# Spectral-mixing kernel: the stage of units written in another order, with a fifth bank for its second layer

## The chip, the cores and the metric

The kernel runs on the 8 cores of one Trainium2 chip. All cores run the same program on different images. The time is device microseconds of the slowest core, as the median of several runs.

## The reference

The input is 16 images of 32 x 32 pixels with 384 channels. Two residual blocks follow each other; what matters here is the first.

```
x = x + L0(groupnorm(x))
x = x + L1(groupnorm(x))

L0:  h   = (relu(x @ w_pw1)) ** 2 * scale + bias          # 384 -> 768 channels
     f   = rfft2(h)                                       # 32 x 17 frequencies, complex
     f   = 8 blocks of 96 channels each
     o1  = relu(f (complex) @ w1 + b1)                    # layer one, per block
     o2  = softshrink(o1 (complex) @ w2 + b2, 0.01)       # layer two, per block
     y   = irfft2(o2) + h
     out = y @ w_pw2                                      # 768 -> 384
L1:  conv 384 -> 16, four resized 3x3 convolutions weighted by a gate
     (top 2 of 4, from the mean of the image), conv 16 -> 384
```

## The kernel before

Each core works on six images, one after the other: four whose means it needs for the gate, and its own two. Images are counted b = 0 to 5. An image's work is a long list that is written out by hand for each engine in turn; five engines run their lists side by side and meet only at semaphores. There is no scheduler: the order in the text is the order on the engine.

For one image TensorE does, in order: the products of the first pointwise layer (`pw1`, L547 to L549) with the forward transforms of the first half of the channels (`transform`, L558) and the inverse transforms of the image before between them; then the stage of units; then the output products (`pw2`, L633 to L635), which go straight from the frequencies to the 384 channels.

The stage of units is what is changed. The eight blocks of 96 channels go in four pairs (`PAIRS`), and a pair goes through in two units, u even with 256 of the 544 frequencies and u odd with 288. A block's complex result has 192 rows, more than the 128 rows of a product. So layer one of a unit is two products over the full array, one per block (`layer1_x`, L580), and one that takes the remaining 64 rows of both blocks side by side, each in a half of the array (`layer1_y`, L590). ScalarE turns each into hidden values with bias and relu (`hidden`, L890), from two PSUM banks used in turn (banks 6 and 7). Layer two does the same for the unit before: four products from the full rows, two blocks by real and imaginary part (`layer2_x`, L603), into four banks, and four that add the remaining 64 rows (`layer2_y`, L613). VectorE then drains each of the four banks with two instructions (`shrunk`, L1045 and L1049, numbered n = 4u + i), which are the soft threshold; only then may layer two of the next unit write that bank.

The forward transforms of the second half of the channels, six groups (tiles 3 to 5, each with even and odd rows), run between the units. A transform writes banks 4 and 5; ScalarE copies one of them (`fold_copy`, L877), VectorE makes sum and difference (`fold`, L1020 and L1022), then VectorE (`fold_even`) or GpSimd (`fold_odd`) spreads them into the spectrum. The next transform waits for the fold. A tile has 128 channels and a block 96, so the fourth block of each half (blocks 3 and 7) is put together from pieces of three tiles, which SP moves by DMA (`move_spectrum`); after layer two the pieces go back by DMA (`move_last`). The results are split into a high and a low part, `mixed_hi` on ScalarE (L897) and `mixed_lo` on GpSimd (L1440), which the output products read.

The unit loop on TensorE, and the wait that ties layer two to VectorE:

```
for u in range(UNITS + 1):
    for group in group_of(u, -1) if u > 0 else ():
        transform(b, *group)
...
    if not last:
        layer1_x(b, u, 0)
        layer1_x(b, u, 1)
    for i in range(4) if u > 0 else ():
        layer2_x(b, u - 1, i)
    for group in group_of(u, 0):
        transform(b, *group)
...
    if not last:
        layer1_y(b, u)
```

VectorE's list holds, between the drains and folds, the statistics of the image before (`bn_x1`, `aggregate`, `within`, `variance`), whose result the next load of the input buffer waits for; in image 4 the gate's small steps, and in image 5 the normalized input of the convolution (`conv1`) of the core's first own image.

Of the kernel before, what the change touches and what calls it, by code (L numbers as in the profile page):

```python
# [32 lines left out]
PAIRS = ((0, 1), (3, 2), (4, 7), (5, 6))  # L33
# [140 lines left out]
def build(nc, x, w_pw1, star, mlp1_in, mlp2_in, w_pw2, c1w, c1b, clw, clb, c2, gate_w, gate_b, tables, stencils, out, at):  # L174
    with ExitStack() as ctx:
# [8 lines left out]
        front_bank, l2_bank, col_bank, l1_bank, small_bank = bank[0:2], bank[0:4], bank[4:6], bank[6:8], bank[4]  # L184
        pw2_bank = bank[6:8] + bank[5:6] + bank[0:4] + bank[6:8]
# [171 lines left out]
        def group_of(u, late):  # L357

            g = 2 * HT + 2 * u + late
            return [divmod(g, 2)] if g < 4 * HT else []  # L360
# [35 lines left out]
        def splits_of(v):  # L396

            half = v % 2
            if v < 4:
                return [(k, half) for k in range(HT)] if v >= 2 else []  # L400
            return [(tile_of(kb), half) for kb in PAIRS[v // 2] if kb % HB != HT]
# [14 lines left out]
        def c1_bank(j, half):  # L416
            return (bank[4:6], bank[2:4])[j][half]
# [26 lines left out]
        def _(sp):  # L444
# [52 lines left out]
            for b in range(NI):  # L497
# [6 lines left out]
                move_spectrum(b, 0)  # L504
                move_spectrum(b, 1)
# [3 lines left out]
                for tile in range(2, 2 * HT):  # L509
                    move_spectrum(b, tile)  # L510
# [17 lines left out]
        def _(pe):  # L528
# [65 lines left out]
            def layer2_x(b, v, i):  # L594
# [4 lines left out]
                if v > 0:  # L599
                    pe.wait_ge(soft_sb, 4 * UNITS * b + 4 * (v - 1) + i + 1)  # L600
                elif i < 2:
                    pe.wait_ge(relu_sb, 2 * NT * (b + 1) - (1, 0)[i])
                mm(l2_bank[i][0:BS, 0:hi - lo], w2x[:, kb, part * BS:(part + 1) * BS], mid[:, v % 2, i % 2, 0:hi - lo],  # L603
                   start=True, stop=False)

            def layer2_y(b, v):
# [3 lines left out]
                for i in range(4):  # L610
                    kb, half, part = item(4 * v + i)
                    rows_ = slice(i % 2 * YB, (i % 2 + 1) * YB)
                    mm(l2_bank[i][0:BS, 0:hi - lo], w2y[rows_, v // 2, part * BS:(part + 1) * BS], mid[rows_, v % 2, 2, 0:hi - lo],  # L613
                       start=False, stop=True).then_inc(l2_ps, 1)

            def bias_through():
# [3 lines left out]
                for k in range(2 * HT):  # L620
                    t = mm(bank[5][:, 0:C], bias_rows[:, k].rearrange("p f r n -> p (f r n)"), w_pw2_in[:, k, :],
# [3 lines left out]
            def pw2_half(b, i, m):  # L625

                if m == 1:
                    pe.wait_ge(mix_sb, SPLITS * (b + 1))
# [10 lines left out]
            def pw2(b):  # L639
                pe.wait_ge(mix_sb, SPLITS * b + SPLITS // 2)  # L640
# [4 lines left out]
                if b == NI - 1:  # L645
                    pe.wait_ge(taps_sb, TAPS)
                elif b > 0:
                    pe.wait_ge(var2, b)
                ahead = 7
                for i in range(ahead):  # L650
                    if i >= 3:
# [67 lines left out]
            def pool_images():  # L719
                pe.wait_ge(pool_in_ready, NGATE)  # L720
                for k in range(KC):
                    i = mm(col_bank[0][0:R, 0:NGATE], c1w_sb[:, k, 0:R], pool_in[:, k, :], start=(k == 0), stop=(k == KC - 1))
# [816 lines left out]
```

## Time and profile before

| | |
|---|---|
| median of 3 runs | 922.55 us (921.02 to 923.18) |
| profiled execution | 923.26 us, span of its slowest core 921.5 us (all cores 914.2 to 921.5) |
| TensorE busy | 840.8 us, 91% of the span |
| VectorE, GpSimd, ScalarE busy | 541.3, 273.3, 257.9 us (59%, 30%, 28%) |
| chain of work that ended last | TensorE 73%, VectorE 17%, DMA 3%, nothing over 2% else |

The profile is that of the slowest core, core 7. A row of the timeline names start and length in microseconds, engine, line and operation, output <- inputs, the shape and the number of instructions that it merges; in brackets stands how long the engine was idle before it and who released it. A product in full precision is recorded as two instructions. Lengths of merged products overlap their successors, so the time a group takes is read from its start to the next start. In a table by windows each row is a stretch: its bounds, its length, and for TensorE, its weight loads, VectorE, ScalarE and GpSimd the busy time with the number of instructions, then the granted clock of TensorE as a share of its full level, the busy share of the DMA engines and what they moved.

### The profile page before, as it was taken

How to read it: one execution, taken by the hardware profiler on the slowest of the kernel's cores; microseconds unless marked ns; L12 is line 12 of the kernel's file. 1: busy time of each engine (PE TensorE's matmuls, PEld its weight loads, DVE VectorE, ACT ScalarE, POOL GpSimd, SP SyncE). 2: the span in 40 equal slices, each digit the busy share in tenths (PEclk: the TensorE clock that was granted, in tenths of full speed). 3: DMA queues.
4: the chain of work that ended last, by engine and by line, in shares of the span. 5: the costliest groups of instructions: out<-in, count | busy, mean ns of one | idle time of the engine just before them, and what ended most of it. 6: DMA issues, size and time to landing. Idle time of an engine off the chain costs nothing.

```text
span 921.5 us, 12808 instructions; the slowest of 8 cores (914.2 to 921.5 us)
## 1 busy us (share of the span) xinstructions
PE 840.8 (91%) x4862; PEld 680.7 (74%) x4862; DVE 541.3 (59%) x1300; ACT 257.9 (28%) x494; POOL 273.3 (30%) x407
## 2 busy tenths in 40 slices
PE   0969999998999998999998999998999998999987
PEld 0867559996559996559996659997657997657963
DVE  4464556277666276666276665376766458663364
ACT  2233231332231332241332231232231332233111
POOL 0351261242151243152243142144142044243000
PEclk9998999999999999999999999999999999999987
DMA  9410100102010102010102010102010100030003
GB/s 231 89 63 19 25 20 2 68 7 87 21 29 2 68 7 87 22 28 1 69 8 86 22 28 1 69 7 87 21 29 1 69 1 19 19 96 11 7 1 137
DMA packets 20000, 38.39 MB, mean 42 GB/s; under 512 B 8516, under 2 KB 9604, under 8 KB 19812
## 3 DMA queue, kind: packets, MB, share of 16 engines
q1 hardware_dynamic: 19940, 37.58, 14.1%
q8 instruction: 39, 0.64, 0.3%
q14 instruction: 21, 0.17, 0.1%
HBM read 24.39 MB, written 3.15 MB: 30 GB/s over the span
## 4 chain that ended last, share of the span: by engine, by line
PE 73%; DVE 17%; DMA 3%; issue 2%; POOL 2%; ACT 1%; SPq 0%; DVEq 0%; ACTq 0%; POOLq 0%
PE bank L603 7%; PE bank L633 6%; PE bank L558 6%; PE bank L634 6%; PE bank L635 6%; PE bank L580 6%; PE bank L547 5%; PE bank L549 5%; PE bank L548 5%; PE bank L590 4%; PE bank L685 3%; PE bank L613 3%; DVE mix_soft L1045 3%; DVE mix_soft L1049 3%; PE bank L708 3%
## 5 line engine op out<-in xcount | busy, mean ns | idle before, releaser
L1426 POOL TENSOR_TENSOR hid<-hid 128x384 f32<-128x384 f32 x96 | 85.8, 894 | 225.8 <-ACT hid L864 225.8
L1440 POOL TENSOR_TENSOR mix_lo<-mix_soft,mix_hi 128x512 fp32r<-128x512 f32 (+1 forms) x72 | 97.4, 1374 | 145.5 <-ACT mix_hi L897 145.5
L603 PE MATMUL bank<-mid,w2x 128*96 128x256 f32 (+1 forms) x384 | 108.5, 407 | 14.3 <-DVE mix_soft L1049 11.9
L580 PE MATMUL bank<-spec,w 96*128 96x256 f32 (+1 forms) x384 | 107.1, 422 | 11.2 <-DMA spec<-spec 7.8
L633 PE MATMUL bank<-w_pw_hi,mix_hi 128*128 128x384 f32 (+1 forms) x324 | 110.5, 341 | 0.3 <-DVE gate_sb L1182 0.3
L547 PE MATMUL bank<-w_pw_hi,xn_hi 128*128 128x384 f32 x288 | 102.0, 354 | 8.9 <-DVE xn_lo L1118 8.9
L634 PE MATMUL bank<-w_pw_lo,mix_hi 128*128 128x384 f32 (+1 forms) x324 | 109.0, 336 | 0.0
L635 PE MATMUL bank<-w_pw_hi,mix_lo 128*128 128x384 f32 (+1 forms) x324 | 108.9, 336 | 0.0
L558 PE MATMUL bank<-tab,hid 128*128 128x136 f32 x576 | 82.3, 287 | 21.8 <-DVE mix L1022 14.3
L603 PEld LDWEIGHTS bank<-mid,w2x 128*96 128x96 f32 x384 | 59.5, 166 | 56.0 <-issue 38.4
L558 PEld LDWEIGHTS bank<-tab,hid 128*128 128x128 f32 x576 | 74.5, 192 | 35.6 <-issue 23.7
L1045 DVE SCALAR_TENSOR_TENSOR mix_soft<-bank,above_at,spec 96x256 f32<-96x256 f32 (+1 forms) x144 | 70.5, 489 | 49.6 <-PE bank L613 49.5
L580 PEld LDWEIGHTS bank<-spec,w 96*128 96x128 f32 x384 | 73.0, 200 | 36.0 <-issue 22.9
L548 PE MATMUL bank<-w_pw_lo,xn_hi 128*128 128x384 f32 x288 | 97.9, 340 | 0.0
L549 PE MATMUL bank<-w_pw_hi,xn_lo 128*128 128x384 f32 x288 | 97.8, 340 | 0.0
L1010 DVE TENSOR_TENSOR hid<-hid 128x384 f32<-128x384 f32 x48 | 27.8, 580 | 99.3 <-POOL hid L1426 99.3
L864 ACT ACTIVATE hid<-bank 128x384 f32<-128x384 f32 x96 | 47.3, 492 | 134.3 <-PE bank L549 134.3
L437 POOL TENSOR_TENSOR spec<-mix 128x136 f32<-128x136 f32 x72 | 34.0, 493 | 141.4 <-DVE mix L1022 141.4
L1049 DVE SCALAR_TENSOR_TENSOR mix_soft<-bank,below_at,mix_soft 96x256 f32<-96x256 f32 (+1 forms) x144 | 71.5, 497 | 5.1
L890 ACT ACTIVATE mid<-bank,bias1x 128x256 f32<-128x256 f32 (+1 forms) x96 | 46.9, 488 | 96.6 <-PE bank L580 96.6
L1020 DVE TENSOR_TENSOR mix<-bank,mix 128x272 f32<-128x272 f32 x72 | 31.3, 434 | 68.2 <-ACT mix L877 67.5
L547 PEld LDWEIGHTS bank<-w_pw_hi,xn_hi 128*128 128x128 f32 x288 | 55.0, 191 | 9.9 <-issue 8.2
(168 smaller groups left out, 1328.2 us busy)
## 6 DMA issues: line engine op xcount, KB each, us to landing
xin<-in_x SPq DMA_DIRECT2D x33, 512.0 KB, 5.9
spec<-spec SPq DMA_DIRECT2D x36, 136.0 KB, 2.3
mix_soft<-last_soft SPq DMA_DIRECT2D x36, 72.0 KB, 2.0
mix_soft<-last_soft SPq DMA_DIRECT2D x36, 64.0 KB, 2.0
x_last<-in_x SPq DMA_DIRECT2D x3, 512.0 KB, 6.5
out<-xin SPq DMA_DIRECT2D x6, 256.0 KB, 2.3
out<-x_last SPq DMA_DIRECT2D x6, 256.0 KB, 2.3
hid<-in_w_pw SPq DMA_DIRECT2D x3, 384.0 KB, 13.8
```

What stands on the lines that cost most here:

```text
L547: mm(o, hi, w_pw1_hi[:, k, cols], start=(k == 0), stop=False)
L548: mm(o, hi, w_pw1_lo[:, k, cols], start=False, stop=False)
L549: i = mm(o, xn_lo[:, k, t], w_pw1_hi[:, k, cols], start=False, stop=(k == KC - 1))
L558: i = mm(fold_banks(b, tile, parity)[t // 2][:, t % 2 * 2 * NFOLD:(t % 2 + 1) * 2 * NFOLD], hid_m[m][:, 2 * t + 1 - parity, j * P:(j + 1) ...
L580: t = mm(o, w1[:, kb, r, 0:P], spec[:, slot(kb), r, lo:hi], start=(r == 0), stop=(r == 1))
L603: mm(l2_bank[i][0:BS, 0:hi - lo], w2x[:, kb, part * BS:(part + 1) * BS], mid[:, v % 2, i % 2, 0:hi - lo], start=True, stop=False)
L633: mm(o, hi, w_pw2_hi[:, k, :], start=(k == 0), stop=False)
L634: mm(o, hi, w_pw2_lo[:, k, :], start=False, stop=False)
L635: t = mm(o, lo, w_pw2_hi[:, k, :], start=False, stop=(k == 2 * HT - 1))
L1045: v.scalar_tensor_tensor(into, z, above_at[:, kb, part:part + 1], spec[:, slot(kb), part, lo:hi].rearrange("p (f n) -> p f n", n=H), ALU.m ...
L1049: v.scalar_tensor_tensor(into, z, below_at[:, kb, part:part + 1], into, ALU.min, ALU.add).then_inc(soft_sb, 1)
L1440: g.tensor_tensor(half_of(mix_lo[tile], half), half_of(mix_soft[tile], half), half_of(mix_hi[:, tile], half), ALU.subtract).then_inc(mix_s ...
```

## The change

In the stage of units TensorE's order becomes layer1_x, layer1_y, a transform, layer2_x, layer2_y, and at the head of units 2 to 4 another transform; all six transforms move to a place later. ScalarE and VectorE follow: a unit's three activations stand together, VectorE drains one bank of the unit, folds a transform, and drains the other three, and the statistics of the image before are dealt out over units 0 to 3. From product 16 on (the second half of the units) layer two takes five banks in turn instead of four, the fifth being bank 5, which is free when the last transform is folded. The pairs change so that blocks 4 and 5 go before 7 and 6. The output products get another order of banks to match, and wait for each half of the frequencies apart. The small products of the gate and of the means share bank 4, the gate's steps come one unit later, and the convolution of image 5 moves from the head of unit 7 to behind the last layer2_x. The load of the next image stands behind the moves of tiles 2 and 3 in SP's queue. Nothing that is computed changes.

```diff
-PAIRS = ((0, 1), (3, 2), (4, 7), (5, 6))
+PAIRS = ((0, 1), (3, 2), (4, 5), (7, 6))
...
-        front_bank, l2_bank, col_bank, l1_bank, small_bank = bank[0:2], bank[0:4], bank[4:6], bank[6:8], bank[4]
-        pw2_bank = bank[6:8] + bank[5:6] + bank[0:4] + bank[6:8]
+        front_bank, l2_bank, col_bank, l1_bank, small_bank = bank[0:2], bank[0:4] + bank[5:6], bank[4:6], bank[6:8], bank[4]
+        pw2_bank = bank[6:8] + bank[0:4] + bank[5:8]
...
+        def group_of(u, beside):
+            g = 2 * HT + 2 * (u - 1) - 1 + beside
+            return [divmod(g, 2)] if 2 * HT <= g < 4 * HT and u < UNITS else []
+        def l2_at(n):
+            return n % 4 if n < 16 else (n - 16 + 4) % 5
+        def freed_by(n):
+            return max((m for m in range(n) if l2_at(m) == l2_at(n)), default=-1)
...
-                move_spectrum(b, 0)
-                move_spectrum(b, 1)
+                for tile in range(HT + 1):
+                    move_spectrum(b, tile)
                 if more and b > 0:
                     sp.wait_ge(bn2, 2 * KC * b)
                     load(b + 1, xin, x_front)
...
-                if m == 1:
-                    pe.wait_ge(mix_sb, SPLITS * (b + 1))
+                pe.wait_ge(mix_sb, SPLITS * b + HT * (2 * m + (1 if 2 * i < SPLIT[0][1] // H else 2)))
...
@@ TensorE, iteration
-                    for group in group_of(u, -1) if u > 0 else ():
+                    for group in group_of(u, 0):
                         transform(b, *group)
-                    if own >= 0 and u == 7:
-                        conv1(own, 0)
-                        conv1(own, 1)
                     if not last:
                         layer1_x(b, u, 0)
                         layer1_x(b, u, 1)
+                        layer1_y(b, u)
+                    for group in group_of(u, 1):
+                        transform(b, *group)
                     for i in range(4) if u > 0 else ():
                         layer2_x(b, u - 1, i)
-                    for group in group_of(u, 0):
-                        transform(b, *group)
                     if not tail and u == 5:
                         bias_through()
-                    if not last:
-                        layer1_y(b, u)
+                    if own >= 0 and last:
+                        conv1(own, 0)
+                        pe.wait_ge(soft_sb, 4 * UNITS * b + 4 * (UNITS - 1))
+                        conv1(own, 1)
...
@@ VectorE, iteration
-                    for n in range(4 * (u - 2), 4 * (u - 1)) if u >= 2 else ():
+                    if u >= 2:
+                        shrunk(b, 4 * (u - 2))
+                    for group in group_of(u, 0):
+                        fold(b, *group)
+                    for n in range(4 * (u - 2) + 1, 4 * (u - 1)) if u >= 2 else ():
                         shrunk(b, n)
...
+                    for group in group_of(u, 1):
+                        fold(b, *group)
+                        fold_even(b, group[0])
+                    if tail:
+                        if 1 <= u <= 3:
+                            bn_x1(b - 1, 2 + u)
+                        if u == 3:
+                            aggregate(b - 1, bn2, mv2)
```

TensorE's list, units 0 to 2 of image 1, before (line 580 is layer1_x, 590 layer1_y, 603 layer2_x, 613 layer2_y, 558 a transform):

```order
L580 MATMUL bank<-spec,w 128x256 x4
L558 MATMUL bank<-tab,hid 128x136 x4
L590 MATMUL bank<-spec,w 64x256 x4
L558 MATMUL bank<-tab,hid 128x136 x4
L580 MATMUL bank<-spec,w 128x288 x4
L603 MATMUL bank<-mid,w2x 96x256 x4
L558 MATMUL bank<-tab,hid 128x136 x4
L590 MATMUL bank<-spec,w 64x288 x4
L613 MATMUL bank<-mid,w2y 96x256 x4
L558 MATMUL bank<-tab,hid 128x136 x4
L580 MATMUL bank<-spec,w 128x256 x4
L603 MATMUL bank<-mid,w2x 96x288 x4
```

The same place now (584 is layer1_x, 594 layer1_y, 610 layer2_x, 620 layer2_y, 562 a transform):

```order
L584 MATMUL bank<-spec,w 128x256 x4
L594 MATMUL bank<-spec,w 64x256 x4
L584 MATMUL bank<-spec,w 128x288 x4
L594 MATMUL bank<-spec,w 64x288 x4
L562 MATMUL bank<-tab,hid 128x136 x4
L610 MATMUL bank<-mid,w2x 96x256 x4
L620 MATMUL bank<-mid,w2y 96x256 x4
L562 MATMUL bank<-tab,hid 128x136 x4
L584 MATMUL bank<-spec,w 128x256 x4
L594 MATMUL bank<-spec,w 64x256 x4
L562 MATMUL bank<-tab,hid 128x136 x4
L610 MATMUL bank<-mid,w2x 96x288 x4
```

The two transforms of units 0 and 1 are behind the layer-one products of both units now, and the half-array products of layer one stand between full ones.

TensorE's list, unit 6 of image 1, before, with the banks and with the semaphores each row waits for (`mid_sb` is ScalarE's activations, `soft_sb` VectorE's drains, `spec_moved` the pieces of a block):

```order
L580 MATMUL bank6<-spec,w1 128x256 [waits mid_sb,spec_sb_odd,spec_sb_even]
L580 MATMUL bank7<-spec,w1 128x256 [waits mid_sb,spec_sb_odd,spec_sb_even]
L603 MATMUL bank0<-mid,w2x 96x288 [waits soft_sb,mid_sb]
L603 MATMUL bank1<-mid,w2x 96x288 [waits soft_sb,mid_sb]
L603 MATMUL bank2<-mid,w2x 96x288 [waits soft_sb,mid_sb]
L603 MATMUL bank3<-mid,w2x 96x288 [waits soft_sb,mid_sb]
L590 MATMUL bank6<-spec,w1 64x256 [waits mid_sb]
```

And now:

```order
L584 MATMUL bank6<-spec,w1 128x256 [waits spec_moved_1_1,spec_moved_1_2,spec_moved_1_0,mid_sb,spec_sb_odd,spec_sb_even]
L584 MATMUL bank7<-spec,w1 128x256 [waits mid_sb,spec_sb_odd,spec_sb_even]
L594 MATMUL bank6<-spec,w1 64x256 [waits mid_sb]
L610 MATMUL bank3<-mid,w2x 96x288 [waits soft_sb,mid_sb]
L610 MATMUL bank5<-mid,w2x 96x288 [waits soft_sb,mid_sb]
L610 MATMUL bank0<-mid,w2x 96x288 [waits soft_sb,mid_sb]
L610 MATMUL bank1<-mid,w2x 96x288 [waits soft_sb,mid_sb]
```

Layer one's half-array products reuse bank 6 behind one product pair, layer two has banks 0 to 3 and 5, and the wait for moved pieces, which stood in unit 4, stands here.

VectorE's list of image 1, from the end of unit 1 (1045 and 1049 are a drain, 1020 and 1022 a fold), before:

```order
L1033 TENSOR_SCALAR spec<-spec,small 128x1
L1045 SCALAR_TENSOR_TENSOR mix_soft_56<-bank,above_at,spec 96x8x32
L1049 SCALAR_TENSOR_TENSOR mix_soft_56<-bank,below_at,mix_soft_56 96x8x32
L1045 SCALAR_TENSOR_TENSOR mix_soft_57<-bank,above_at,spec 96x8x32
L1049 SCALAR_TENSOR_TENSOR mix_soft_57<-bank,below_at,mix_soft_57 96x8x32
```

And now (1049 and 1053 are a drain, 1024 and 1026 a fold, 1075 a piece of the statistics):

```order
L1037 TENSOR_SCALAR spec<-spec,small 128x1
L1075 BN_STATS stat<-xin 128x6
L1049 SCALAR_TENSOR_TENSOR mix_soft_56<-bank,above_at,spec 96x8x32
L1053 SCALAR_TENSOR_TENSOR mix_soft_56<-bank,below_at,mix_soft_56 96x8x32
L1024 TENSOR_TENSOR mix<-bank,mix 128x272
L1026 TENSOR_TENSOR mix<-bank,mix 128x272
L1049 SCALAR_TENSOR_TENSOR mix_soft_57<-bank,above_at,spec 96x8x32
L1053 SCALAR_TENSOR_TENSOR mix_soft_57<-bank,below_at,mix_soft_57 96x8x32
```

A fold now stands between the first drain of the unit and the second, and a piece of the statistics behind the fold before it.

## Rows read from the trace of the kernel before

**Rows 1.** By windows: the units of images 0, 1, 2, 4 and 5.
```profile
68.00:137.02 69.02, 64.98 (x316) 40.87 (x316) 35.98 (x93) 22.20 (x46) 24.16 (x37) 0.93 0.09 21
211.27:275.32 64.05, 56.97 (x309) 35.88 (x308) 41.58 (x106) 20.22 (x41) 21.84 (x36) 1.00 0.16 47
349.56:415.31 65.75, 58.67 (x309) 36.90 (x309) 41.57 (x106) 20.22 (x41) 21.83 (x36) 0.97 0.16 46
...
629.57:697.35 67.78, 60.20 (x320) 37.90 (x319) 43.10 (x116) 20.41 (x42) 22.46 (x37) 0.95 0.16 45
772.38:841.14 68.76, 61.90 (x321) 37.93 (x320) 44.11 (x112) 23.22 (x47) 23.48 (x36) 1.00 0.16 44
```

**Rows 2.** By windows: the stretch between the units of images 1 and 2.
```profile
275.32:349.56 74.24, 74.24 (x486) 72.95 (x485) 42.95 (x98) 19.67 (x36) 22.29 (x32) 1.00 0.08 26
```

**Rows 3.** Timeline of TensorE, units 1 to 3 of image 1.
```profile
218.73 1.17 PE L558 MATMUL bank<-tab,hid 128*128 128x136 f32 x8 [2.02 <-DVE mix L1022]
219.74 2.10 PE L580 MATMUL bank<-spec,w 96*128 96x288 f32 x8
221.68 1.89 PE L603 MATMUL bank<-mid,w2x 128*96 128x256 f32 x8
223.41 1.09 PE L558 MATMUL bank<-tab,hid 128*128 128x136 f32 x8
224.43 1.19 PE L590 MATMUL bank<-spec,w 96*64 96x288 f32 x8
225.55 1.11 PE L613 MATMUL bank<-mid,w2y 64*96 64x256 f32 x8
226.58 1.19 PE L558 MATMUL bank<-tab,hid 128*128 128x136 f32 x8
227.62 1.89 PE L580 MATMUL bank<-spec,w 96*128 96x256 f32 x8
229.34 2.42 PE L603 MATMUL bank<-mid,w2x 128*96 128x288 f32 x8
...
232.98 1.08 PE L590 MATMUL bank<-spec,w 96*64 96x256 f32 x8
233.99 1.22 PE L613 MATMUL bank<-mid,w2y 64*96 64x288 f32 x8
235.14 1.19 PE L558 MATMUL bank<-tab,hid 128*128 128x136 f32 x8
```

**Rows 4.** Timeline of TensorE ahead of the units: a transform among full-array products.
```profile
192.74 1.09 PE L558 MATMUL bank<-tab,hid 128*128 128x136 f32 x8
193.66 1.05 PE L708 MATMUL bank<-tab,spec 128*128 128x128 f32 x8
```

**Rows 5.** Timeline of ScalarE: the first activation of unit 2.
```profile
228.68 0.47 ACT L890 ACTIVATE mid<-bank,bias1x 128x256 f32<-128x256 f32 x1 [0.41 <-PE bank L580]
```

**Rows 6.** Timelines of TensorE and VectorE at the last layer two of image 1.
```profile
268.98 1.11 PE L613 MATMUL bank<-mid,w2y 64*96 64x256 f32 x8
...
274.18 1.21 PE L613 MATMUL bank<-mid,w2y 64*96 64x288 f32 x8
...
269.69 0.48 DVE L1045 SCALAR_TENSOR_TENSOR mix_soft<-bank,above_at,spec 96x256 f32<-96x256 f32 x1 [2.55 <-PE bank L613]
...
272.93 0.48 DVE L1049 SCALAR_TENSOR_TENSOR mix_soft<-bank,below_at,mix_soft 96x256 f32<-96x256 f32 x1
```

**Rows 7.** The page: GpSimd's low parts, and the DMA of moved pieces to landing.
```profile
L1440 POOL TENSOR_TENSOR mix_lo<-mix_soft,mix_hi 128x512 fp32r<-128x512 f32 (+1 forms) x72 | 97.4, 1374 | 145.5 <-ACT mix_hi L897 145.5
...
mix_soft<-last_soft SPq DMA_DIRECT2D x36, 72.0 KB, 2.0
```

**Rows 8.** Timelines: bias products of image 0, convolution and shifted copies of image 5.
```profile
112.80 4.03 PE L621 MATMUL bank<-xn_place,bias_rows 128*128 128x384 f32 x12
...
824.69 5.39 PE L742 MATMUL bank<-xn_place,c1w_sb 128*96 128x512 f32 x12
...
835.32 1.34 ACT L915 ACTIVATE xn_place<-bank,c1b_sb 32x512 f32<-32x512 f32 x2
```

More of the change, by code:

```diff
@@ L396, in splits_of @@
         def splits_of(v):
[L398 to L401, printed above, removed]
+            return [(HT * (v // 4) + k, v % 2) for k in range(HT)] if v % 4 >= 2 else []
         def soft_done(v):
@@ L416, in c1_bank @@
         def c1_bank(j, half):
-            return (bank[4:6], bank[2:4])[j][half]
+            return ((bank[4], bank[0]), bank[2:4])[j][half]
         def shift_of(s, half):
@@ L508, in _ @@
                     load(b + 1, xin, x_front)
-                for tile in range(2, 2 * HT):
+                for tile in range(HT + 1, 2 * HT):
                     move_spectrum(b, tile)
@@ L955, in iteration @@
                 for u in range(UNITS + 1):
-                    for group in group_of(u, -1) if u > 0 else ():
+                    for group in group_of(u, 0):
                         fold_copy(b, *group)
@@ L960, in iteration @@
                         hidden(b, u, 1)
-                    if u >= 5:
+                        hidden(b, u, 2)
+                    for group in group_of(u, 1):
+                        fold_copy(b, *group)
+                    if u in (5, 6):
                         mixed_hi(b, u - 3)
-                    for group in group_of(u, 0):
-                        fold_copy(b, *group)
-                    if u < UNITS:
-                        hidden(b, u, 2)
                     if not tail and 1 <= u <= 2 * HT:
                         w_pw2_upper(u - 1)
-                    if b == NGATE and u == UNITS:
-                        gate_exp()
-                    if own >= 0 and u == 7:
-                        shifted(own, 0)
-                        shifted(own, 1)
+                if own >= 0:
+                    shifted(own, 0)
+                    shifted(own, 1)
+                if b == NGATE:
+                    gate_exp()
                 mixed_hi(b, UNITS - 2)
@@ L1325, in iteration @@
                                 pool_means(b - 1)
-                    if own >= 0 and u == 7:
-                        clear_borders(own)
-                        unshifted(own, 0)
-                        unshifted(own, 1)
-                for n in range(4 * (UNITS - 1), 4 * UNITS):
+                shrunk(b, 4 * (UNITS - 1))
+                if own >= 0:
+                    clear_borders(own)
+                    unshifted(own, 0)
+                    unshifted(own, 1)
+                if b == NGATE:
+                    gate_order()
+                for n in range(4 * (UNITS - 1) + 1, 4 * UNITS):
                     shrunk(b, n)
                 if b == NGATE:
+                    gate_mask()
                     gate_softmax()
@@ L1466, in iteration @@
                     fold_odd(b, tile)
-                for u in range(5, UNITS + 1):
-                    if tail and u == 6:
-                        rstd(b - 1, var2, rstd2)
-                    mixed_lo(b, u - 3)
-                    if not tail:
-                        for k in range(2 * HT * (u - 5) // 4, 2 * HT * (u - 4) // 4):
-                            w_pw2_rest(k)
+                mixed_lo(b, 2)
+                mixed_lo(b, 3)
+                if tail:
+                    rstd(b - 1, var2, rstd2)
+                else:
+                    for k in range(2 * HT):
+                        w_pw2_rest(k)
                 mixed_lo(b, UNITS - 2)
```

94 lines of the change are left out of this document (39 added, 55 removed).

## The prediction

> **What bounds the kernel now.** I read the lengths of the stages first, then TensorE's instructions in order of time inside one of them, then VectorE, ScalarE and GpSimd at the places where TensorE waits. The profiled execution took 923.26 us, 0.71 more than the median of the runs shown, 922.55. Each of the six images passes a stage of units and then a stretch of other products. In that stretch TensorE is busy without a gap, 74.24 of 74.24 us at full clock [rows 2], and the three stretches after images 0, 2 and 3 read alike; nothing is to be had there. In the units of image 1 it is busy 56.97 of 64.05 us [rows 1], and even that hides waiting, since products that wait for their banks inside one merged row count as busy. So the stage is worth its length minus the time that its products need when nothing holds them.
>
> I call the full-array products of layer one L1x (L580), the half-array ones L1y (L590), those of layer two L2x (L603) and L2y (L613), the forward transform T (L558). Unhindered lengths are read from start to start [rows 3]. Even units (256 columns): L1x 227.62 to 229.34, 1.72; L2x 221.68 to 223.41, 1.73; L1y 232.98 to 233.99, 1.01; L2y 225.55 to 226.58, 1.03. Odd units (288 columns): L1x 219.74 to 221.68, 1.94, and L2x, as wide, the same; L1y 224.43 to 225.55, 1.12; L2y 233.99 to 235.14, 1.15. Four units of each: 4 x 5.49 + 4 x 6.15 = 46.56 us. T takes 0.92 among full products (192.74 to 193.66 [rows 4]), but 1.02 in front of L1y (223.41 to 224.43) and 1.04 behind L2y (226.58 to 227.62 [rows 3]): an edge between full-array and half-array work costs about 0.10. Six T without edges are 5.52, the two group means 0.4 (an estimate for two products of 3 columns).
>
> Image 1 has 11 runs of half-array work today, so 22 edges, 2.3 us: 46.56 + 5.52 + 0.4 + 2.3 = 54.8. The stage takes 64.05; 9.3 us are waiting. The rows show where: T waits for VectorE's fold of the group before it, 2.02 idle ahead of 218.73 [rows 3]; behind the last unit's L2y at 268.98 TensorE could start the last L2x at 270.01 and the last L2y 2.1 later, but that one starts at 274.18, 2.1 lost to VectorE draining four banks [rows 6]; and L2x waits some tenths in most units for the same.
>
> **The change, part by part.**
>
> *Order.* L1y goes right behind L1x, ahead of L2x, and each T goes behind L1y. The T waits vanish: the first T of the units comes 6.2 us after the stage's start (1.72 + 1.01 + 1.94 + 1.12 and four edges), where today it comes behind one L1x, and between one T and the next lie at least 2.8 us of other products (L1x, L1y, an edge), while the statistics that keep VectorE from the fold are spread over the next units.
>
> *L2x against VectorE.* The first of a unit's four drains starts 0.71 behind L2y (268.98 to 269.69), and the four end 3.72 later, at 273.41 [rows 6]: 0.93 each. Today only L1x lies between L2y and the next L2x, so its third and fourth product wait. Now L1x and L1y lie between, 1.03 + 1.82 + 1.11 = 4.0 us behind L2y's start, and from unit 4 on a fifth bank means that the fourth product needs only the third drain, 0.71 + 3 x 0.93 = 3.5. No wait. Two places remain. In unit 4 a fold stands between the drains: I take 0.2. The last L2x has no L1x in front: its fourth product needs the third drain of unit 6, 3.5 and 0.18 for the signal (274.18 less a product of 0.49 and an edge, against 273.41), and would start at 1.03 + 0.10 + 1.5 = 2.63: 1.05. New waits 1.25.
>
> *L1y against ScalarE.* This wait the new order adds: L1y reuses the bank of the unit's first L1x. Its activation runs from 228.68 to 229.15 [rows 5], and L1y would start at 229.34, where L2x starts today [rows 3]: 0.19 to spare for the signal, more in odd units. I take nothing; bound: 0 to 0.2 in each of 48 units, 0 to 9.6 us, and L2x and then VectorE would queue behind it.
>
> *Edges.* 16 runs of half-array work instead of 11, so 32 edges: 3.3 us, 1.0 more per image. Bound: nothing (five boundaries of L1y to L2y go away, whose price no row separates) to 0.25 per edge, 2.5; I take 0.10, which the T rows give. The Trainium skill, TensorEngine Tiling (Array Packing), Key Properties, says that a change of tiling mode drains the engine, which speaks against this change; the T rows agree in kind. With the unhidden 398 cycles at 2.4 GHz of TensorE: Matmul & The Clock Gate, Single matmul latency, from the same Trainium skill, as an estimate for an edge, 0.17, the sum would be 0.7 per image longer, 4 us in all.
>
> *Pairs.* Block 7, whose spectrum needs pieces moved by DMA, goes from unit 4 to unit 6, so its wait goes. Tiles 3 to 5 now all finish in units 6 and 7, and their pieces, ScalarE's copies and GpSimd's subtractions come last. The drain that the last pieces wait for ends 2.5 us after the output products begin (1.15 of L2y back, 0.71 on, three drains); the pieces take 2.0 and their issue [rows 7], three copies and three subtractions at 1.37 [rows 7] follow: about 11 us in. The output products need them behind 99 products of 384 columns, at 2.4 GHz 0.16 each, an estimate of 16 us. Hidden with 5 to spare; without that cover each us late costs one.
>
> *SP's queue.* Tiles 2 and 3 now move ahead of the next image's load, tiles 4 and 5 behind it, and the load waits for statistics that end in unit 3. The tiles are needed in unit 6, the load behind the units: hidden, with 10 us or more. VectorE's moved statistics fill time in which it idles.
>
> **The sum.** Images 1 to 3: 46.56 + 5.52 + 0.4 + 3.3 + 1.25 = 57.0. Gains: 7.0 for image 1; 8.7 for images 2 and 3 (65.75 today at clock 0.97 against 64.05 at 1.00 [rows 1]: the 1.7 more are a dip of the clock to its lower level behind the T wait, which goes). Image 4 adds the gate's small products, 0.7: 57.7 of 67.78, 10.1. Image 5: its convolution of 5.4 [rows 8] moves whole and stands ahead of the last L2y; the third output product then waits for ScalarE's shifted copies, two in 1.34 [rows 8] and as many again, 0.9: 57.0 + 5.4 + 0.3 (its normalization) + 0.9 = 63.6 of 68.76, 5.2. Image 0 has no means, but 4.0 of bias products [rows 8], and starts at the lower clock behind a wait that stays (0.93 over 69.02 is 4.8 lost; I keep 3.6): 64.2, gain 4.8. Together 7.0 + 17.4 + 10.1 + 5.2 + 4.8 = 44.5: 923.26 - 44.5 = 878.8 profiled, **878** as a median. A measurement of this kernel can't tell less than 0.2%, 1.8 us, from no change.
>
> **The rivals.**
> - *L1y waits for ScalarE* by 0.2 each time: 888. For it, only 0.19 is spare; against it, the activation's recorded end lies ahead of the need.
> - *The clock still falls* in each of five images, 1.7 each: 886. For it, image 2 fell where image 1, with the same waits, did not [rows 1], so it hangs on little; against it, no wait near 2 us is left.
> - *Edges and the remaining waits cost nothing*: 6 x (1.0 + 1.25) less, 864.
> - *The waits only move*: VectorE is late with a fold or a drain, and L2x waits some tenths in each unit as today, 3 us per image: 896. Against it, VectorE is busy 41.58 of 64.05 us [rows 1].
> - *The other side: the late tiles.* If the pieces, copies and subtractions of tiles 3 to 5 come later than the second halves of the output need them, TensorE stands there. Spare are 5 us; to eat the gain they would have to be 5 + 44.5 / 6 = 12.4 us later than reckoned in each image; at 14 us, 932. Against it, pieces land in 2.0 [rows 7]; they would need a queue blocked by the load, which is long over.
>
> **How the numbers follow.** Forecast 0.69 (its own range 872 to 885), L1y 0.08, clock 0.07, nothing lost 0.07, waits moved 0.05, late tiles 0.04. The range, 864 to 893, takes in the first four and the upper bounds of the edges (9) and of L1y (9.6), one at a time. Slower 0.03 and same 0.01 come from the late tiles; faster is the rest, 0.96.
>
> **What would show it.** Right: stages of about 57 us in images 1 to 3 at clock 1.00, no idle time ahead of T or for the pieces, about 1 us ahead of the last L2x and nothing ahead of the others, and 74.2 still between the stages. Wrong: idle time ahead of L1y released by ScalarE; L2x held by VectorE in each unit; L1x or L1y much longer than 1.82 and 1.11 from start to start; TensorE idle in the second halves of the output, released by GpSimd.

## The result and the profile after

The changed kernel takes **885.39 us** (883.37 to 885.63) against 922.15 for the kernel before (921.02 to 923.18, run beside it): a ratio of 0.9597, 95% interval 0.9578 to 0.9615. The forecast was 878, with a range of 864 to 893: the gain is 36.8 us where 44.5 were forecast. The profiled execution took 885.4 us, its span is 883.6 on core 6. Some executions of any of these kernels run with the cores of one die, or of both, at a lower granted clock and take some per cent longer: no ratio uses them, and the copies one unit later, where nearly all ran so, have none. The stages of units, by windows of the changed kernel (start and end, length, busy time of TensorE, weight loads, VectorE, ScalarE and GpSimd, granted clock, DMA share, GB/s), in the order image 1, image 2, image 5, image 0, then the stretch behind image 1 and all that follows image 5:

```profile
207.62:264.44 56.82, 56.17 (x309) 35.76 (x309) 40.44 (x106) 17.97 (x37) 18.05 (x33) 1.00 0.18 47
338.69:395.51 56.82, 56.17 (x310) 35.76 (x309) 40.44 (x106) 17.97 (x37) 18.05 (x33) 1.00 0.20 47
733.22:800.50 67.28, 63.06 (x321) 38.59 (x320) 42.42 (x108) 17.75 (x37) 17.98 (x33) 0.97 0.18 42
66.46:133.36 66.90, 66.33 (x316) 40.94 (x316) 36.00 (x93) 19.89 (x42) 20.77 (x34) 0.90 0.07 17
264.44:338.69 74.25, 74.25 (x487) 72.96 (x485) 43.20 (x99) 21.90 (x40) 26.17 (x34) 1.00 0.12 31
800.50:883.60 83.10, 70.92 (x358) 54.04 (x356) 39.76 (x83) 18.33 (x33) 8.54 (x7) 0.89 0.12 43
```

Images 1 and 2 took 64.05 and 65.75 us [rows 1] and now take 56.82 each, and the dip of the clock in image 2 is gone; image 3 reads the same 56.82, image 4 57.35 instead of 67.78. Image 0 gained 2.1 us and image 5 1.5, each read from the slowest core; over all cores image 0 took 66.31 to 69.02 before and takes 64.97 to 68.40 now, image 5 68.76 to 70.46 before and 62.39 to 68.21 now. What TensorE waits for, summed over the span (total us, times, longest; left out are the two longest, at the start of the program, one of 0.3 ahead of image 4's output products, and those behind image 5's units):

```profile
PE bank L562 <- DVE mix L1026: 4.2, 3, 1.7
PE bank L594 <- ACT mid L895: 3.6, 1, 3.6
PE bank L584 <- ACT w2y L941: 3.4, 1, 3.4
PE bank L610 <- DVE last_soft L1053: 2.2, 12, 0.2
...
PE bank L610 <- DVE mix_soft L1053: 1.4, 6, 0.3
```

The three waits of the transform (L562) lie ahead of the units of image 0, at the start of the program. Inside the units no transform waits and no product waits for moved pieces. L2x (L610) waits at the end of an image only. One line is new: a single wait of L1y (L594) for ScalarE, 3.6 us. It lies in image 5, as the timelines of TensorE, ScalarE and SyncE's queue show:

```profile
773.19 1.99 PE L584 MATMUL bank<-spec,w 96*128 96x256 f32 x8
778.75 1.08 PE L594 MATMUL bank<-spec,w 96*64 96x256 f32 x8 [3.57 <-ACT mid L895]
779.77 3.85 PE L610 MATMUL bank<-mid,w2x 128*96 128x288 f32 x8
```

```profile
770.25 0.50 ACT L895 ACTIVATE mid<-bank,bias1y 128x288 f32<-128x288 f32 x1 [0.63 <-PE bank L594]
776.67 1.67 ACT L902 ACTIVATE mix_hi<-mix_soft 128x512 fp32r<-128x512 f32 x3 [5.92 <-DMA mix_soft<-last_soft]
778.25 0.82 ACT L895 ACTIVATE mid<-bank,bias1x 128x256 f32<-128x256 f32 x2
```

```profile
764.90 1.72 SPq L483 DMA_DIRECT2D x_last<-in_x  x3
766.66 29.22 SPq L498 DMA_DIRECT2D mix_soft<-last_soft  x9
```

L1x of unit 6 starts at 773.19 and needs an activation for L1y to follow. In ScalarE's program the copy of tiles 0 to 2 (L902) stands ahead of that activation, and this copy idles 5.92 us for pieces moved by DMA. In front of the pieces SyncE has issued the load of x_last, 1.5 MB, at 764.90. In images 0 to 4 no load stands between the last spectrum tile and the pieces. Behind the wait L2x takes 3.85 us from its start to its end, where the same product takes 2.18 in images 1 to 3: the clock has fallen to the lower of its levels, 1.2 of 2.4 GHz (granted clock 0.50 from 779.80 to 783.20).

How late the pieces come differs from core to core. The activation keeps L1y waiting on each of the eight, by 0.35 to 3.57 us, and image 5 takes 62.39 to 68.21 us; the clock dips in it on five of them. Core 6, whose rows these are, has the longest wait.

### The profile page after: what moved, and what is told of

Its sections match the earlier page's. It is cut to its first block, busy times and chain, and to the rows that moved or that the text cites. A ratio compares the mean times of both kernels' runs of the same rounds, so it can differ in the third digit from the quotient of the medians.

```text
span 883.6 us, 12839 instructions; the slowest of 8 cores (874.3 to 883.6 us)
## 1 busy us (share of the span) xinstructions
PE 834.2 (94%) x4862; PEld 676.9 (77%) x4862; DVE 537.8 (61%) x1300; ACT 257.5 (29%) x494; POOL 272.3 (31%) x407
## 4 chain that ended last, share of the span: by engine, by line
PE 87%; DVE 7%; DMA 2%; issue 1%; ACT 1%; SPq 1%; POOL 0%; DVEq 0%; ACTq 0%; POOLq 0%
PE bank L584 10%; PE bank L610 9%; PE bank L562 8%; PE bank L639 6%; PE bank L640 6%; PE bank L641 6%; PE bank L551 6%; PE bank L594 6%; PE bank L553 6%; PE bank L552 6%; PE bank L620 5%; PE bank L690 4%; PE bank L713 3%; PE bank L700 2%; PE bank L747 1%; DMA tab<-in_tables 1%
## 5 line engine op out<-in xcount | busy, mean ns | idle before, releaser
L1441 POOL TENSOR_TENSOR mix_lo<-mix_soft,mix_hi 128x512 fp32r<-128x512 f32 (+1 forms) x72 | 95.2, 1355 | 135.0 <-ACT mix_hi L902 135.0
L610 PE MATMUL bank<-mid,w2x 128*96 128x256 f32 (+1 forms) x384 | 104.9, 407 | 3.9 <-DVE last_soft L1053 2.2
L584 PE MATMUL bank<-spec,w 96*128 96x256 f32 (+1 forms) x384 | 102.2, 411 | 3.4 <-ACT w2y L941 3.4
L610 PEld LDWEIGHTS bank<-mid,w2x 128*96 128x96 f32 x384 | 58.2, 165 | 42.7 <-issue 23.5
L562 PEld LDWEIGHTS bank<-tab,hid 128*128 128x128 f32 x576 | 73.8, 191 | 20.1 <-issue 17.6
L562 PE MATMUL bank<-tab,hid 128*128 128x136 f32 x576 | 83.2, 288 | 4.2 <-DVE mix L1026 4.2
L639 PEld LDWEIGHTS bank<-w_pw_hi,mix_hi 128*128 128x128 f32 (+1 forms) x324 | 59.0, 182 | 5.1 <-issue 2.5
```

The costliest lines, as they stand in the source:

```text
L562: i = mm(fold_banks(b, tile, parity)[t // 2][:, t % 2 * 2 * NFOLD:(t % 2 + 1) * 2 * NFOLD], hid_m[m][:, 2 * t + 1 - parity, j * P:(j + 1) ...
L584: t = mm(o, w1[:, kb, r, 0:P], spec[:, slot(kb), r, lo:hi], start=(r == 0), stop=(r == 1))
L610: mm(l2_bank[l2_at(n)][0:BS, 0:hi - lo], w2x[:, kb, part * BS:(part + 1) * BS], mid[:, v % 2, i % 2, 0:hi - lo], start=True, stop=False)
L639: mm(o, hi, w_pw2_hi[:, k, :], start=(k == 0), stop=False)
L1441: g.tensor_tensor(half_of(mix_lo[tile], half), half_of(mix_soft[tile], half), half_of(mix_hi[:, tile], half), ALU.subtract).then_inc(mix_s ...
```

## The experiments

Each ratio is to the kernel before, run beside it. The first four start from the changed kernel. Those from the fifth on start from the first (878.92 us), since image 5's wait would hide what they change; only "L1y forward alone" starts from the kernel before, and the last from the one called "Together".

**The load behind the pieces.**

```diff
-                if not more:
-                    load(b, x_last, x_again)
                 for m in range(2):
                     move_last(b, m)
+                if not more:
+                    load(b, x_last, x_again)
```

> The changed kernel, but in image 5 SyncE issues the load of x_last behind the moves of the pieces instead of ahead of them. Theory: the 1.5 MB load stands ahead of the pieces in the queue of image 5, so ScalarE's copy of tile 0 idles 5.9 us, its activation for unit 6 comes late, L1y waits 3.6 and the clock falls for the next L2x (3.85 instead of 2.1). Without it the stage of image 5 takes about 62 us instead of 67.3 and the kernel about 880.5 us. Rival: the pieces are late because VectorE's drains end late; then the stage stays at 67 and the time at 885.

Measured: 878.92 us, ratio 0.9532 (0.9517 to 0.9547). The stage of image 5, by windows, and its unit 6 on TensorE and ScalarE:

```profile
734.75:796.72 61.97, 61.32 (x321) 37.72 (x320) 42.41 (x108) 17.85 (x37) 18.06 (x33) 1.00 0.08 20
```

```profile
774.72 1.99 PE L584 MATMUL bank<-spec,w 96*128 96x256 f32 x8
776.65 1.08 PE L594 MATMUL bank<-spec,w 96*64 96x256 f32 x8
777.66 2.18 PE L610 MATMUL bank<-mid,w2x 128*96 128x288 f32 x8
```

```profile
772.19 1.66 ACT L902 ACTIVATE mix_hi<-mix_soft 128x512 fp32r<-128x512 f32 x3
```

The copy no longer idles, the wait and the dip are gone, 67.28 has become 61.97, and the stage reads 61.97 on all eight cores. The three pieces of this copy (64 KB each) land 2.0 us after their issue, where it was 8.1 on core 6 and 5.7 on core 1. The theory holds and its rival falls.

**The copies one unit later.**

```diff
-                    if u in (5, 6):
-                        mixed_hi(b, u - 3)
+                    if u in (6, 7):
+                        mixed_hi(b, u - 4)
```

> The changed kernel, but ScalarE copies tiles 0 to 2 behind the activations of units 6 and 7 instead of 5 and 6, in every image. Theory: it is ScalarE's order that hands the late pieces of image 5 on to TensorE; the pieces land as late as before, but no activation stands behind them: the wait of 3.6 goes, about 880.5 us. Rival: the activation of unit 6 is late for another reason (its own products or VectorE): 885. If the output products then wait for GpSimd's subtractions at their start, more than 886.

No forecast time came true. L1y's wait for ScalarE is gone from the list on every core, so ScalarE's order did hand it on. But in each of images 1 to 5 a new wait for VectorE takes its place. In image 1 VectorE and then TensorE stand as follows:

```profile
268.10 0.29 DVE L1133 TENSOR_SCALAR pool_in<-mv,gst 128x3 f32<-128x3 f32 x1 [5.59 <-POOL gst L1450]
```

```profile
269.43 0.70 PE L610 MATMUL bank<-mid,w2x 128*96 128x288 f32 x2 [3.60 <-DVE last_soft L1053]
```

GpSimd's small power (L1450) stands in its program behind the six subtractions that follow these copies, VectorE waits for it ahead of the drains, and the last L2x waits for VectorE. That stage takes 61.75 us at a clock of 0.97. The executions took 928.59 to 1035.41 us. No core of any of them takes less than 902.3, and none of the changed kernel more than 883.8: the move costs.

**L1y back behind L2x**, in the changed kernel (ScalarE's activation of it moves behind the fold's copy; the edit is shown in short).

```diff
                         layer1_x(b, u, 1)
-                        layer1_y(b, u)
                     for group in group_of(u, 1):
                         transform(b, *group)
                     for i in range(4) if u > 0 else ():
                         layer2_x(b, u - 1, i)
+                    if not last:
+                        layer1_y(b, u)
```

> The changed kernel, with L1y put back behind L2x in every unit and ScalarE's activation of it behind the fold's copy; everything else of the change stays. Theory of the prediction: L1y ahead of L2x is what gives VectorE time; without it L2x of units 1 to 3 waits some 0.5 us each for its drains and the transforms for their folds, 3 us per image less some 1.2 of edges saved: 890 to 897 us. Rival: the fifth bank, the later transforms and the spread statistics suffice, and L1y ahead only costs its edges, about 1.2 us per image: 877 to 880 us.

Measured: 882.32 us, 0.9578 (0.9561 to 0.9595), between the two. The whole time misleads here: image 5 still has the load in front and loses less by it (65.90 us on the slowest core, 64.28 to 64.31 on the other seven). Images 1 to 3 tell: each takes 57.96 us at full clock, 1.14 more than 56.82, where 1.8 was the theory's. L2x waits again where units have transforms, as in image 1:

```profile
228.65 1.47 PE L610 MATMUL bank<-mid,w2x 128*96 128x256 f32 x6
230.44 0.64 PE L610 MATMUL bank<-mid,w2x 128*96 128x256 f32 x2 [0.33 <-DVE mix_soft L1057]
```

In units without transforms it does not wait, and there one unit costs 6.02 us (248.12 to 254.14 in its timeline) against 6.19 in the changed kernel (247.59 to 253.78): two edges less, 0.085 us each, net of the boundary of L1y to L2y that comes in for them. No transform waits in the units here, though the theory expected it, so L1y ahead is not what took those waits away.

**Four banks** for layer two (`l2_at` gives `n % 4`, the convolution of image 5 takes bank 5).

> The changed kernel with four banks for layer two throughout; the convolution of image 5 uses the bank left over. Theory of the prediction: with L1x and L1y ahead of L2x four drains end in time, so only the last L2x of an image loses, one drain of 0.93 us: about 5.4 us in all, 890 to 891 us. Rival: the fifth bank is what keeps L2x of units 4 to 7 free; then some 0.5 us more in each of 18 units, about 900 us.

Measured: 888.81 us, 0.9649 (0.9636 to 0.9663). Image 1 takes 57.73, 0.91 more, all of it at the last L2x, which begins later:

```profile
260.00 1.11 PE L620 MATMUL bank<-mid,w2y 64*96 64x256 f32 x8
261.91 0.70 PE L610 MATMUL bank<-mid,w2x 128*96 128x288 f32 x2 [0.81 <-DVE last_soft L1052]
```

The mechanism and its size per image are as expected, the rival falls. Over the kernel it is 3.4 us and not 5.4. Why is not shown; image 5, where the lateness of the pieces differs from core to core, takes 63.29 to 68.06 us here and 62.39 to 68.21 in the changed kernel.

**The signs earlier** (ScalarE's four sign changes of the weights between the activations of image 0, one behind each).

> The changed kernel with the load of x_last behind the pieces (878.9 us), and ScalarE turns the signs of the weights between the activations ahead of the transforms of image 0, not behind its fold copies. The wait of 3.40 us ahead of unit 0 falls to about 0.8 (GpSimd's spectrum of tile 1 is done some 2.6 us earlier). Theory: the stall is what lowers the clock for the first units, so the stretch at half clock shortens too: 871 to 874 us. Rival: the clock stays low as long as before, since the transforms ahead wait for VectorE anyway: 876 us.

Measured: 878.31 us, 0.9532 (0.9519 to 0.9546), no difference that can be told from 878.92. The wait fell from 3.40 to 2.4 us and is then one for VectorE's fold; the stretch at the lower clock is as long as before. A miss for the theory, and the rival's 2.6 us were too much: behind ScalarE stood another wait.

**The first transform of image 0 ahead of its first L1y**, as in the kernel before (it leaves its later place; the same on ScalarE and VectorE).

```diff
                         layer1_x(b, u, 1)
+                    if b == 0 and u == 0:
+                        transform(b, HT, 0)
+                    if not last:
                         layer1_y(b, u)
```

> The changed kernel with the load of x_last behind the pieces (878.9 us), and in image 0 alone the first transform of the units stands between the L1x and the L1y of unit 0, as in the kernel before, not in unit 1. Theory: two runs of half-array work right behind the first L1x hold the clock at its lower level (9.6 to 16 us from the start of the units now, 4.5 to 7.4 in the kernel before); with the transform there it rises some 5 us earlier and image 0 takes 2 to 3 us less: 876 us. Rival: the order has nothing to do with it: 879 us.

Measured: 874.05 us, 0.9486 (0.9473 to 0.95), 4.9 less than 878.92, where 3 were expected. In the changed kernel the start of the units of image 0 on TensorE reads

```profile
66.46 3.75 PE L584 MATMUL bank<-spec,w 96*128 96x256 f32 x8 [3.40 <-ACT w2y L941]
70.14 1.97 PE L594 MATMUL bank<-spec,w 96*64 96x256 f32 x8
...
78.31 2.02 PE L562 MATMUL bank<-tab,hid 128*128 128x136 f32 x8
80.16 1.89 PE L610 MATMUL bank<-mid,w2x 128*96 128x256 f32 x8
```

and with the transform (L564 here) in front of L1y (L596)

```profile
66.44 3.75 PE L586 MATMUL bank<-spec,w 96*128 96x256 f32 x8 [3.40 <-ACT w2y L946]
69.98 1.28 PE L564 MATMUL bank<-tab,hid 128*128 128x136 f32 x8
71.20 1.08 PE L596 MATMUL bank<-spec,w 96*64 96x256 f32 x8
```

All products run at half speed for 13.7 us there (66.46 to 80.16; the two rows left out are L1x and L1y of unit 1) and for about 4.5 here; the stage takes 62.31 us instead of 66.90. So here the order of the products behind the stall decides how long the lower clock lasts. Before it rose the engine had done L1x and a transform here, and two rounds of L1x and L1y and a transform there; what in them matters stays open.

**L1y behind L2x in units 5 to 7 only.**

> The changed kernel with the load of x_last behind the pieces (878.9 us), and L1y behind L2x in units 5 to 7 only. Theory: with five banks no drain is late there, so L1y ahead only costs two edges of 0.085 us in each of these units: 0.5 us per image, 3 us in all, 876 us, and stages of 56.3 us instead of 56.82. Rival: L2x then waits for VectorE's drains there: stages of 57 us or more, 880 us.

Measured: 878.56 us, 0.9528 (0.9512 to 0.9544), not told apart from 878.92. The stages of images 1 to 3 take 56.51, 0.31 less: the edges are saved in units 6 and 7 only, as in unit 5 the product of the group mean, which stood behind L2x, now stands between two half-array runs. Image 5 takes 62.84 us on four cores and 64.1 to 64.5 on the other four, where it took 61.97: its last L2x waits 1.35 us for a drain, and on those four the clock falls.

**L1y forward alone, in the kernel before** (the same move, and nothing else of the change).

> The kernel before with one part of the change: L1y right behind L1x, and ScalarE's activations in that order. Theory of the prediction: the waits of L2x in the middle units go (2.3 us per image) and five more edges come in, while the waits of the transforms, of block 7's pieces and of the last L2x stay: 1 to 2 us less per image, 908 to 916 us. Rival: alone it only costs edges, since VectorE's folds come late as before: 922 to 928 us.

Measured: 940.47 us, 1.0204 (1.0187 to 1.0222): slower, past both. In image 1 the transform of unit 0 and the one at the head of unit 1 now stand right behind each other:

```profile
216.82 1.08 PE L590 MATMUL bank<-spec,w 96*64 96x256 f32 x8
218.24 1.19 PE L558 MATMUL bank<-tab,hid 128*128 128x136 f32 x8 [0.33 <-DVE hid L1010]
222.47 1.17 PE L558 MATMUL bank<-tab,hid 128*128 128x136 f32 x8 [3.04 <-DVE mix L1020]
223.47 3.79 PE L580 MATMUL bank<-spec,w 96*128 96x288 f32 x8
```

L1y was what covered the fold between them. The wait is 3.04 us (2.02 before [rows 3]), and L1x behind it runs at the lower clock. Over the kernel, on the slowest cores, L2x's waits for drains fall from 13.1 to 8.6 us, which is the theory's part. But the transforms' waits grow from 21.0 to 28.7 and the wait for the moved pieces from 7.8 to 13.7, and the clock falls more often (0.93 to 0.97 in the stages of images 1 to 3).

**The old pairs** (PAIRS alone put back).

> The changed kernel with the load of x_last behind the pieces (878.9 us), and the old pairing of blocks: block 7, whose spectrum needs moved pieces, in unit 4, blocks 5 and 6 in units 6 and 7. Theory: the moves of tiles 3 to 5 land late for unit 4 and, with the transforms one place later than in the kernel before, later still: 1.5 to 4 us of waiting ahead of L1x of unit 4 in each image, in some with a fall of the clock behind it: 888 to 912 us. Rival: the order leaves the moves enough time: 879 us.

Measured: 946.87 us, 1.028 (1.0266 to 1.0295). The wait inside unit 4, where the second block of its pair is the one with moved pieces, is far over what was expected: 48.6 us over the six images, 9.7 the longest. In images 0 and 1 it reads

```profile
98.71 1.03 PE L584 MATMUL bank<-spec,w 96*128 96x256 f32 x4
105.06 2.04 PE L584 MATMUL bank<-spec,w 96*128 96x256 f32 x4 [5.32 <-DMA spec<-spec]
...
242.23 1.03 PE L584 MATMUL bank<-spec,w 96*128 96x256 f32 x4
252.58 2.05 PE L584 MATMUL bank<-spec,w 96*128 96x256 f32 x4 [9.32 <-DMA spec<-spec]
```

Most of it comes with the later transforms: in images 0 and 5, where no load stands among the moves of the tiles, the wait is 5.32 and 5.47 us already. In images 1 to 4 the load of the next image comes on top. It is held until the statistics of unit 3, goes out at 241.93, and tiles 4 and 5 go out behind it at 243.31:

```profile
241.93 1.28 SPq L483 DMA_DIRECT2D xin<-in_x  x3
243.31 3.37 SPq L490 DMA_DIRECT2D spec<-spec  x2
```

They take 7.3 us from issue to landing there, and 2.3 in image 5; the wait in images 1 to 4 is 9.10 to 9.71 us on this core and 6.84 to 9.77 over all. This is read from the images side by side; no run moves the load alone. The rest of the loss is time at the lower clock: image 1 takes 69.26 us at 0.90.

**All statistics in unit 0.**

> The changed kernel with the load of x_last behind the pieces (878.9 us), and all statistics of the image before in unit 0 on VectorE, as in the kernel before. Theory from the profile after: VectorE idles 4.0 us ahead of its first fold of the units, and the three statistics and the aggregate that come back take some 2.3: hidden, 878 to 880 us. Rival: spreading them is what freed the transforms: 1 to 2 us per image, 885 to 890 us.

Measured: 878.02 us, 0.9531 (0.9517 to 0.9544), as expected: hidden, with the stages of images 1 to 3 at 56.68 to 56.69, 0.13 less than with the statistics spread, and no transform waits in the units. Nor do any with L1y behind L2x, while both runs with the transforms in their old places have these waits: their later place is what took them away.

**Together.** The load behind the pieces, the first transform of image 0 in its old place, the signs earlier, and L1y behind L2x in units 5 to 7 of images 0 to 4:

> The changed kernel with the load of x_last behind the pieces, the first transform of image 0 ahead of the first L1y (874.05 us with these two), the signs turned earlier (1.0 us at the start of the units) and L1y behind L2x in units 5 to 7 of images 0 to 4 (0.3 us each): 871 to 872 us. Rival: the slowest core is set by a fall of the clock in the tail, whatever stands ahead: 873 to 875 us.

Measured: 870.43 us, 0.9449 (0.9436 to 0.9462), a little under the expectation and well under the changed kernel's 0.9597.

**A sixth bank** on top of that, for the first product of the last L2x (bank 6, free behind the last activation of L1x; the output products take banks 7, 5, 0, 6, 1, 2, 3).

> The kernel named best (870.4 us), with the first product of the last L2x of each image in the bank that layer one has left (bank 6), so that each of its later products needs a drain one place earlier; the output products take their banks in another order. The last L2x takes 3.32 us after the change where 2.04 would be its unhindered length with one edge. Theory: that wait is VectorE's drains, and a bank more is worth one drain, 0.93 us: stages of 55.5 us instead of 56.5, 5.6 us in all, 865 us. Rival: the output products then wait by as much for the drains of the last L2x, which start no earlier: 870 us.

Measured: 868.55 us, 0.9428 (0.9414 to 0.9442), the fastest median, with an interval that overlaps the last. The last L2x of image 1 takes 2.41 us, from its start to that of L2y, where it took 3.32, and the timeline lists no wait between its products (L614 is L2x here):

```profile
252.37 2.48 PE L614 MATMUL bank<-mid,w2x 128*96 128x288 f32 x8
```

The stages shrink by 0.91 us, 56.51 to 55.60, in each of images 1 to 3 and by as much in 4 and 5: the size is as expected. Of some 5 us the medians show 1.9. A part is lost in a place that neither theory nor rival named: behind image 4 the output products (L643) wait for VectorE's gate steps, 0.95 to 2.25 us over the cores where it was 0.26.

```profile
658.52 0.44 PE L643 MATMUL bank<-w_pw_hi,mix_hi 128*128 128x384 f32 x1 [0.98 <-DVE gate_sb L1203]
```

The stretch between images 4 and 5 takes 0.7 us more than in "Together" on five cores and 2.0 to 3.2 on three. How much of the rest goes to the stretch behind image 5, below, is not told apart.

## Why the prediction came out as it did

Of its terms, by the profiled execution:

- *Images 1 to 3*, forecast 57.0: 56.82. *Image 4*, 57.7: 57.35. The waits of the transform and of the pieces went, the clock stayed at 1.00, and the stretches between still take 74.25. Two new waits were forecast, 0.2 in unit 4 and 1.05 at the last L2x. The first reads 0.2 to 0.3: L2x there takes 2.30 from start to start, against 2.11 in unit 6, which holds one edge more. The second reads 1.21: 259.98 to 263.30 is 3.32.

```profile
237.62 2.47 PE L610 MATMUL bank<-mid,w2x 128*96 128x288 f32 x8
239.92 0.28 PE L537 MATMUL bank<-mv,tab 128*128 128x3 f32 x2
...
259.98 0.73 PE L610 MATMUL bank<-mid,w2x 128*96 128x288 f32 x2
260.86 0.70 PE L610 MATMUL bank<-mid,w2x 128*96 128x288 f32 x2 [0.15 <-DVE last_soft L1053]
```

- *Edges*, forecast 0.10 each with 0 to 0.25 as bounds: 0.085. The Trainium skill, TensorEngine Tiling (Array Packing), Key Properties, says that a change of tiling mode drains the engine; the rows agree. The 0.17 that was estimated from the Trainium skill, TensorE: Matmul & The Clock Gate, Single matmul latency, is twice what they show.
- *L1y against ScalarE*, forecast nothing: so it was in 47 of 48 units, on every core. The spare 0.19 us sufficed. The one wait comes from elsewhere, as follows.
- *The late tiles*: about 11 us behind the start of the output products was forecast. In image 1 the last subtraction ends at 275.71, 11.3 behind 264.44, and the second halves do not wait. (The 2.5 for the drain there is 2.35 by its own terms.)
- *Image 5*, forecast 63.6 with 0.9 for a wait in the output products: the stage took 67.28 and that part 0.96 more than in the kernel before, together 4.6 too much. **This step failed.** The paragraph on SP's queue looked at the loads of images that wait for statistics and called the queue hidden; the load of x_last waits for nothing, and the pieces are behind it. The rival of the late tiles named just this, a queue blocked by the load, but took the load for long over and looked for the cost in the output products. In the kernel before the load stood there too, and the pieces were 0.23 us late for ScalarE:

```profile
804.43 1.52 SPq L479 DMA_DIRECT2D x_last<-in_x  x3
```

```profile
814.87 1.67 ACT L897 ACTIVATE mix_hi<-mix_soft 128x512 fp32r<-128x512 f32 x3 [0.23 <-DMA mix_soft<-last_soft]
```

  There ScalarE came to the copy 10.2 us behind the issue of the load, here 5.9 (770.75): the faster units used up what covered it. The Trainium skill, Perfetto Trace Analysis, section Tensor Engine Instruction, calls ScalarE's, VectorE's and GpSimd's queues strictly first in, first out; the trace agrees, as one copy waiting 5.92 us kept back an activation whose own input was there. The 68.76 that the forecast started from was itself the lowest of eight cores; the others took 70.41 to 70.46.
- *Image 0*, forecast 64.2 with 3.6 for the lower clock: 66.90. **Mis-sized**, not missed: the wait ahead of it stayed, but the stretch at the lower clock grew from some 7 us (68.00 to about 75) to 13.7, because the change took the transform from behind the first L1x. With it back, 62.31.
- *What lies outside the stages*: the units start 1.5 us earlier (66.46 against 68.00, another core), and the stretch from the first inverse product to the end is 1.8 us longer (53.89 against 52.11).

These sum up: 3 x 0.2 and 0.35 gained, 1.5 gained, 4.6 + 2.7 + 1.8 lost: 6.6, which is 885.4 less 878.8. The sum sets one core against another, and what lies outside the stages is in part luck: which core came out slowest. The two rivals that had named ScalarE and the clock priced a wait in every unit and a dip in every image. In the units of images 1 to 5 of core 6 both happened once, in image 5, and for a reason that neither named.

That the parts would add was tacit in the working, and it isn't so. L1y forward is worth 1.14 us in each of images 1 to 3 with the rest of the change around it and costs 19 us per kernel without it. The pairs are worth 68 us per kernel beside the later transforms and the new order of loads and moves, where the wait that they removed in the kernel before was 7.8 us in all six images. The spread statistics are worth nothing: without them the stages are 0.13 us shorter.

## What to carry to other kernels

When a change makes a stage shorter, look at every transfer and copy that was only just in time, in each iteration by itself, and above all in the first and last, whose queues differ. Where an order is redone, what each product covered counts as much as what it waits for: the same move cost 2% alone and saved 1.14 us in each of images 1 to 3 with its companions. A bank more in front of a consumer that nothing else covers is worth one drain: 0.91 us per image, taken away or added.

## What the runs showed of the hardware that was not expected

How long the lower clock lasts hung on the order of the products behind the stall, as told above: over all cores the units of image 0 took 64.97 to 68.40 us in the changed kernel, at a granted clock of 0.88 to 0.93, and 62.06 to 63.62 at 0.95 to 0.97 with one transform moved.

A second dip falls on some cores and not on others. Behind image 5 two group means wait 0.76 and 0.91 us for VectorE, in the kernel before, the changed one and the first experiment alike. On core 6 of the changed kernel the convolution behind them runs at the lower clock, and on core 1 of the first experiment it doesn't:

```profile
851.38 0.56 PE L537 MATMUL bank<-gst,tab 128*128 128x3 f32 x2 [0.91 <-DVE gst L1100]
...
857.46 7.46 PE L747 MATMUL bank<-spec,c1w_sb 128*96 128x512 f32 x12
```

```profile
846.06 0.39 PE L537 MATMUL bank<-gst,tab 128*128 128x3 f32 x2 [0.91 <-DVE gst L1100]
...
849.16 5.37 PE L747 MATMUL bank<-spec,c1w_sb 128*96 128x512 f32 x12
```

From the end of image 5's units to the last product the cores of the first experiment take 71.9 to 77.0 us. The program ends with its slowest core, so as long as one of eight falls into this dip, a gain of an us per core shows in part only: in the last experiment one core had no dip there (71.9 us), four had all of it (76.8 to 76.9). What decides on which core it falls stays open.
